# Expert layer of a vision tower: first-layer products grouped by the number of rows they use, and a pair's halves made neighbours

## The edit

`hidden` issues the 128-row products of its three slices in one run, and the 64-row products in another. In the first half of a pair the 128-row run comes first, in the second half the 64-row run. The flag that starts an accumulation is given only for the first slice in each bank, the flag that ends it only for the last. Both halves of a pair (of pairs 1 to 3) now stand next to each other, with the output products of two experts behind them. In pair 1 the product with `b2` still stands between the halves.

```diff
-                for k in range(HU):
-                    part_ = slice((half * HU + k) * P, (half * HU + k + 1) * P)
-                    o = [HID[(first + j) % len(HID)][:, k * T:(k + 1) * T] for j in range(2)]
-                    for j in range(2):
-                        mm(o[j], w1a[:, 2 * pair + j, part_], h2T[:, 0, :], True, False)
-                    for j in range(2):
-                        q = slice(REST * j, REST * j + REST)
-                        ins = mm(o[j], w1b[q, pair, part_], h2T[q, 1, :], False, True)
-                        if k == HU - 1:
-                            ins.then_inc(hid_mm, 1)
+                banks = [HID[(first + j) % len(HID)] for j in range(2)]
+                parts = [slice((half * HU + k) * P, (half * HU + k + 1) * P) for k in range(HU)]
+                def full_height(clears, ends):
+                    for k in range(HU):
+                        for j in range(2):
+                            ins = mm(banks[j][:, k * T:(k + 1) * T], w1a[:, 2 * pair + j, parts[k]], h2T[:, 0, :],
+                                     clears and k == 0, ends and k == HU - 1)
+                            if ends and k == HU - 1:
+                                ins.then_inc(hid_mm, 1)
+
+                def remaining(clears, ends):
+                    for k in range(HU):
+                        for j in range(2):
+                            q = slice(REST * j, REST * j + REST)
+                            ins = mm(banks[j][:, k * T:(k + 1) * T], w1b[q, pair, parts[k]], h2T[q, 1, :],
+                                     clears and k == 0, ends and k == HU - 1)
+                            if ends and k == HU - 1:
+                                ins.then_inc(hid_mm, 1)
+
+                if half == 0:
+                    full_height(True, False)
+                    remaining(False, True)
+                else:
+                    remaining(True, False)
+                    full_height(False, True)
...
+                hidden(pair, 1)
                 expert_out(2 * pair - 2)
-                hidden(pair, 1)
                 expert_out(2 * pair - 1)
             expert_out(EXPERTS - 2)
             expert_out(EXPERTS - 1)
```

## The program it belongs to

```python
# h2: 128 tokens of a core x DIM=192;  E=8, HIDDEN=768
res = jnp.zeros_like(h2)
for e in range(E):
    he = jax.nn.gelu(h2 @ w1[e] + b1[e], approximate=False)
    res = res + cw[:, e:e + 1] * (he @ w2[e] + b2[e])
return x + res.reshape(B, S, D)
```

## The kernel as it stood

| quantity | value |
|---|---|
| measured time, median (lowest to highest of 3) | 154.46 us (153.88 to 157.22) |
| profiled execution, time | 153.45 us |
| profiled execution, span of the slowest core | 151.7 us |
| spans of the 8 cores | 149.9 to 151.7 us |
| granted TensorE clock, mean of a core | 0.971 to 0.983 |
| TensorE busy | 132.4 us (87%) |
| TensorE's weight loads busy | 100.1 us (66%) |
| VectorE busy | 73.7 us (49%) |
| ScalarE busy | 59.6 us (39%) |
| GpSimd busy | 32.0 us (21%) |
| TensorE on the chain of waits | 50% of the span |

### Profiler output for the unedited kernel

The page is one execution under the profiler, slowest core; times in us unless marked ns, Lnnn a source line. Parts: engine busy times, 40 slices in busy tenths (PEclk is TensorE's granted clock), DMA queues, the critical chain, the costliest instruction groups (busy, mean ns, idle before and its releaser), DMA issues.

```text
span 151.7 us, 2437 instructions; the slowest of 8 cores (149.9 to 151.7 us)
## 1 busy us (share of the span) xinstructions
PE 132.4 (87%) x920; PEld 100.1 (66%) x920; DVE 73.7 (49%) x202; ACT 59.6 (39%) x176; POOL 32.0 (21%) x45
## 2 busy tenths in 40 slices
PE   7896697889999899999999999899697777979970
PEld 2652474745765487788888989498356666759960
DVE  0069977533563550011011102446689999628862
ACT  3052210541635135514403434058977797012210
POOL 1029206302300500000000000100699690010001
PEclk9999689999999999999999999999879999999997
DMA  3999999999999999994000000000000000000000
GB/s 101 225 298 306 277 274 263 337 393 282 343 331 333 341 251 217 209 232 134 28 0 0 0 0 4 0 0 0 0 0 4 0 2 2 0 4 2 0 0 26
DMA packets 5180, 19.79 MB, mean 130 GB/s; under 512 B 968, under 2 KB 1616, under 8 KB 4464
## 3 DMA queue, kind: packets, MB, share of 16 engines
q1 hardware_dynamic: 5168, 19.63, 45.1%
HBM read 19.53 MB, written 0.10 MB: 129 GB/s over the span
## 4 chain that ended last, share of the span: by engine, by line
PE 50%; DVE 20%; issue 14%; ACT 5%; DMA 5%; POOL 2%; SPq 1%; POOLq 0%; DVEq 0%; ACTq 0%
PE bank L331 49%; DVE w L1115 6%; DMA late<-in_tok_w 5%; DVE early L874 4%; DVE w L1127 3%; ACT bank L813 2%; POOL rstd L1216 2%; DVE st L895 1%; ACT early L724 1%; DVE half_b L910 1%; DVE h L900 1%; DVE mv L897 1%; ACT b_sb L802 0%; ACT w L791 0%; POOLq L97 0%
## 5 line engine op out<-in xcount | busy, mean ns | idle before, releaser
L331 PE MATMUL bank<-h2T,w 128*128 128x128 f32 (+1 forms) x192 | 25.4, 308 | 0.0
L331 PEld LDWEIGHTS bank<-h2T,w 128*128 128x128 f32 (+1 forms) x192 | 20.0, 187 | 5.0
L1216 POOL TENSOR_TENSOR rstd<-ve,half_neg 128x1 f32<-128x1 f32 x7 | 3.9, 564 | 90.1 <-DVE ve L905 76.9
L331 PE MATMUL bank<-const-bfloat16-1.0 128*128 128x512 bf16 x72 | 21.9, 434 | 1.2 <-PEq L1385 0.8
L758 ACT ACTIVATE he<-bank,cst 128x128 f32<-128x128 f32 x48 | 13.3, 376 | 22.0 <-PE bank L331 22.0
L1282 POOL TENSOR_TENSOR w<-b_sb,w 128x512 f32<-128x512 f32 x12 | 15.1, 1281 | 11.8 <-ACT b_sb L802 11.6
L331 PE MATMUL bank<-w,cst 128*128 128x128 f32 x96 | 13.5, 286 | 4.2 <-DVE w L1127 4.1
L331 PE MATMUL bank<-w,he 128*128 128x192 f32 x96 | 17.2, 332 | 0.0
L1043 DVE SCALAR_TENSOR_TENSOR acc<-bank,cw,acc 128x192 f32<-128x192 f32 x8 | 3.3, 418 | 28.5 <-PE bank L331 28.5
L331 PEld LDWEIGHTS bank<-w,he 128*128 128x128 f32 x96 | 15.4, 190 | 0.8 <-issue 0.2
L331 PEld LDWEIGHTS bank<-w,cst 128*128 128x128 f32 x96 | 11.6, 191 | 6.1 <-DVE w L1127 6.1
(11 more groups left out here) (206 smaller groups left out, 167.0 us busy)
## 6 DMA issues: line engine op xcount, KB each, us to landing
w<-in_w SPq DMA_DIRECT2D x4, 1152.0 KB, 27.0
w<-in_w1a SPq DMA_DIRECT2D x4, 768.0 KB, 23.3
late<-in_tok_w SPq DMA_DIRECT2D x6, 480.0 KB, 9.0
late<-in_f SPq DMA_DIRECT2D x2, 864.0 KB, 25.9
w<-in_w1b SPq DMA_DIRECT2D x4, 384.0 KB, 23.7
qkv_w<-in_qkv SPq DMA_DIRECT2D x2, 432.0 KB, 14.2
f_w<-in_f SPq DMA_DIRECT2D x1, 864.0 KB, 27.4
xdt_wT<-in_xdt_wT SPq DMA_DIRECT2D x1, 576.0 KB, 14.3
```

The lines of the kernel that those rows point to most:

```text
L331: return nc.tensor.matmul(o, l, r, start=first, stop=last)
L1216: G.tensor_tensor(rstd[:, n:n + 1], ve[:, n:n + 1], half_neg[:, n:n + 1], ALU.pow).then_inc(rstd_ready, 1)
```

## Expected

TensorE alone was taken to bound the expert stage. Fewer changes of height save 4.3 us (150.2), with added overlap about 8.5 altogether (146.0); 5.5 was taken between them, predicting 149.0 us, range 145.8 to 151.4.

## Timing with the edit

Change in run time: -3.6%.

The kernel takes 148.96 us after the change (five runs, 148.30 to 149.77) against 154.46 us before: ratio 0.9644, 95% interval 0.9587 to 0.9702, so 4.6 to 6.4 us less. The profiled execution took 148.3 us with a span of 146.5 us on its slowest core, core 1.

The account below looks back on a forecast made before the run.

Parts of the forecast that it names:

- two wrong terms: Expert stage: fewer changes of height save 4.3 us; with overlap in long 64-row runs, about 8.5 us altogether.
- TensorE alone sets the pace of the stage: Expert stage: TensorE sets the pace for 35.27 us from 60.35 us, ending in VectorE's last accumulation at 95.65.
- no new wait comes: Expert stage: reordering adds no wait; ScalarE needs 1.66 us for six slices, and two output blocks give 3.9 us.
- The slower outcome: Start of the next pair: a bank not free exposes 1.66 us at each of three pairs, 158.4 us; slower 0.04.
- A change of height: Hidden products: each switch between 128-row and 64-row products loses 0.107 us; ten fewer in each of 4 pairs save 4.3 us.
- Long runs bring overlap that short ones lack: Joined 64-row runs: two experts' 24 records could fill 13 steps instead of 24, about 8.5 us saved altogether; about equally likely.
- What the stage saves reaches the end: Expert stage: all removed TensorE time reaches the end as long as nothing else takes over.
- The forecast of 5.5 us: Whole kernel: saving taken between 4.3 us without new overlap and about 8.5 us with it, giving 149.0 us.

Follow-up runs that it names:

- another arrangement: The changed kernel, but the second half of a pair also begins with its 128-row products, so the 64-row runs no longer join: 148.60 us.

## Looking back

### Why the time came out as predicted, by two wrong terms

**The main cause.** The change saves TensorE time because the array goes ten times less in each pair of experts between 128-row and 64-row products. Each such change costs 0.197 us: (10.28 - 8.31) / 10. Kernels with twelve, four and two changes in a pair took 10.28, 8.71 (8.70 in another arrangement) and 8.31 us from pair to pair, 0.196 us for a change between the first two and 0.20 between the last two. The kernels with four and with two changes set the flags of their accumulations equally often, so the flags do not make that step; and as the step from twelve to four has the same price for a change, little is left for them there. On a core at full clock the stage shrank from 43.06 to 35.50 us. With both experts' 64-row products forced onto the same half of the array, so that none ran side by side, the same change still saved 1.94 us in each pair, and the time went from 3.4% above the kernel before to 0.5% below it, about 6 us.

**TensorE alone sets the pace of the stage, and no new wait comes: right.** The chain of waits runs through TensorE from the first hidden product to VectorE's last accumulation before and after. ScalarE waited 13.4 us for TensorE in the expert layer instead of 22.0, and TensorE never for ScalarE. Moving the two halves next to each other without grouping took 154.56 us, no difference. The slower outcome, TensorE waiting for ScalarE to free a bank, did not occur.

**A change of height (from 128-row to 64-row products or back) costs 0.107 us, 4.3 us in all: the number of changes was right, the size was half of what it is.** I took the time of a half, subtracted 24 records in strict sequence, and called the rest the cost of six changes. But the four 64-row records of a slice took two steps of 0.107 us, not four. Every slice hid 0.214 us of cost behind that. The starts of single records show it: after a change the weights begin to load 0.1 us later than the next product's turn, and the record behind the first starts another 0.1 us late, which I read as the load itself, hidden by nothing. Ten changes at 0.197 us in four pairs are 7.9 us. The stage gave 7.56: the third and fourth pair gave 1.97 us each, the second 1.77, as the product with `b2` stands between its two 64-row runs, and the first 1.86, for which I have no cause. The Trainium skill, TensorEngine Tiling (Array Packing), section Key Properties, says that "Changing tiling mode (not just tile) drains the TensorE". The trace agrees in that 0.1 us passes at each change without a load or a new product; that this is the drain is my reading.

**Long runs bring overlap that short ones lack, up to 4.2 us more: wrong.** I read four records within 0.49 us as a hint of partial overlap that would grow. I had compared them with 0.59 us for strict sequence and left out that the first record after a change is 0.1 us longer. In strict sequence they would take 0.70 us: with both experts' products on the same half of the array, three already took 0.60. The overlap was complete. (As written, the two terms also add up to 9.0 us and not 8.5: eleven steps of 0.107 us in four pairs are 4.7.) Taking it away made the kernel before 0.65 us slower for each half and the changed one 1.33 us for two halves, about the same; there was nothing left to win. The same section of the Trainium skill's page states that different tiles can execute weight loads and products in parallel; the trace agrees: in a slice of the kernel before two 64-row weight loads start at the same moment, and two products with them.

**What the stage saves reaches the end: true on a core, not quite in the time.** The forecast of 5.5 us was a middle between 4.3 and 8.5 us, and met the measured 5.5 by luck: the stage saved 7.56 us, and the time did not show all of it. From VectorE's last accumulation to the end every core takes 56.0 us before and after, within 0.1, so nothing is lost behind the stage. In the profiled executions the fastest core went from 149.9 to 142.5 us (7.4 less), the slowest from 151.7 to 146.5 (5.2 less), and the time is that of the slowest. This is not of one execution alone: the median span of the eight cores, averaged over 22 executions before and 5 after, went from 151.4 to 144.4 us, 7.0 less. These are two cores of the changed kernel, in stretches of the span: the slowest, core 1,

```profile
10.00:30.00 20.00, 15.76 (x107) 0.83 1.03 281
30.00:53.00 23.00, 22.21 (x166) 1.00 1.00 344
53.00:68.00 15.00, 14.62 (x128) 1.00 1.02 225
68.00:74.00 6.00, 6.00 (x53) 0.82 0.48 133
```

and core 5, at 143.3 us:

```profile
10.00:30.00 20.00, 15.83 (x122) 1.00 1.01 262
30.00:53.00 23.00, 21.91 (x163) 1.00 1.01 342
53.00:68.00 15.00, 15.00 (x137) 1.00 1.02 244
68.00:74.00 6.00, 6.00 (x56) 1.00 0.59 154
```

The columns are the stretch, its length, TensorE's busy time with the records, the granted clock, and the share and rate of DMA. Core 1 lost time twice. In the embedding, 10 to 30 us, its clock averaged 0.83 (it was at 0.50, the 1.2 GHz level, for 6 to 7 us), and it came to the hidden products at 55.13 us instead of 52.89, 2.2 us late. From 68 to 74 us, inside the expert stage, it had 0.82 and its stage took 36.48 us instead of 35.50. Together that is the 3.2 us between the two. The first loss lies ahead of the changed code, and the slowest core of the kernel before had a stretch at 0.50 in the embedding as well (0.91 on average from 10 to 30 us). The second stood at about the same place on all four cores of one die. The Trainium skill, TensorE: Matmul & The Clock Gate, Part 1, describes a limiter that takes a whole die to 13/16 of the clock once three of its cores run dense matmuls and holds it while the load lasts. The level fits, 0.81 in the middle of the stretch; the holding does not: from 75 us the clock was 1.00 again, with TensorE busy without a break to the end of the stage, and the other die never left 1.00 in it. Whether denser hidden products make this more frequent stays open. It is in the trace of the changed kernel and in none of the four traces of experiments with two or four changes of height. But of the ten executions of the changed kernel with its 64-row products on one side, one took 167.66 us with clocks of 0.815 to 0.836 on the four cores of a die, and in none of those 22 executions of the kernel before did any core have a clock below 0.926.

### What to carry to other kernels

When products of different heights alternate on TensorE, count the changes as well as the products: here each cost about as much as two records of 128 columns (0.197 against 0.214 us), and sorting by height removed it without changing the work. The order within a sum was free: in the second half of a pair the 64-row products now come first. Before a gap is read as the cost of a change, find out from single starts whether the neighbours run side by side; an average over a block mixes a hidden gain with a hidden loss. The time shows a saving that is equal on all cores only as well as the slowest core allows, so read it from one stage on a core at full clock.

### What was not expected of the hardware

- A change between 128-row and 64-row products costs about 0.2 us (0.195 to 0.20 by three comparisons of kernels), in either direction by the starts of single records; half of it is, as I read those starts, a weight load that nothing hides.
- Two 64-row products on different halves of the array run side by side without loss, in runs of four records as in runs of 24: 0.22 us for four records.
- They need not alternate. With all of one expert's 64-row products of a half issued before the other's, a pair took only 0.33 us more (8.64 against 8.31 us), while the loss of all overlap cost 1.33 us.
